# Graph attention behind a layer norm: float32 scores on row halves next to the context matmuls, and two projection banks

## The chip, the core and the metric

One core of a Trainium2 chip runs the kernel. TensorE (PE) does the matmuls, with its weight loads listed apart (PEld); VectorE (DVE), ScalarE (ACT) and GpSimd (POOL) do elementwise work; SyncE (SP) issues the DMAs. Each engine takes its instructions in order, and semaphores order the engines among each other. The metric is the device time of one launch in microseconds (us), the median of several runs.

## What is computed

128 graphs of 128 nodes with 384 features each. Per graph: layer norm and relu, three projections with biases, six heads of attention under the graph's adjacency mask, an output projection, and the residual.

```python
h = relu(layernorm(x))                      # 128 x 384 per graph
q, k, v = h @ Wq + bq, h @ Wk + bk, h @ Wv + bv
scores = einsum('hqd,hkd->hqk', q, k) / 8   # 6 heads of 64 features
probs = softmax(where(adj, scores, scores - 9e15))
ctx = einsum('hqk,hkd->hqd', probs, v)
out = x + ctx @ Wf + bf
```

## The kernel before

Everything is written out by hand, with one instruction stream per engine and semaphores between them. A step s stands for one graph, and the steps are software-pipelined: in step s the kernel transposes h of graph s+8, projects v of graph s+1, and works on scores, probabilities, context and output of graphs near s. The loop body holds eight steps; the steps ahead of it (from -11 to 3) and the last ones are unrolled.

The projections run in three passes of float32r matmuls: every operand is split into a high and a low part (ACT writes the high part, DVE the low one), and `three_passes` (L486 to L496) issues hi x hi, hi x lo and lo x hi for each of three chunks of 128 features, nine matmuls in all. q and k are projected for four graphs at once in six tiles of 128 features x 512 columns (`TILE`, numbered 0 to 5), spread over four steps as 1, 2, 2 and 1 tiles (`SHARE`). A step with two tiles is called a double step here, one with one tile a single step. v and the output are projected graph by graph (384 columns).

The scores (L498 to L518) are in three passes as well. `q_parts` holds q's two parts. `k_parts` holds k's two parts with the two heads of a chunk side by side, each with zeros in the other head's 64 rows. So one matmul with 128 x 128 stationary values of q and 256 moving columns of k gives two heads, and a graph takes 3 chunks x 3 passes = 9 matmuls. ACT (L455) and DVE (L692) write these parts: one instruction per part for a q tile, two of 64 rows for a k tile.

The context (L520 to L531) is in plain float32: per head 128 x 64 stationary values of v, 128 moving columns of the transposed probabilities, and the output in PSUM partitions 0 to 63 or 64 to 127 in turn. The trace shows two records for each float32 matmul. Transposes (L535 for h, L602 for the probabilities) are matmuls with a 128 x 128 operand, one record each.

PE's order of a step with tiles is v(s+1), context(s-1), the tiles, transposes of h(s+8), output(s-1), transposes of the probabilities(s), scores(s+1). Steps 124 to 128 have no tiles left and put scores(s+1) first. On DVE the mask and row maximum of graph s+1 (`mask_and_max`, L658, six instructions) stand near the end of a step, ahead of the row moments of graph s+11 (L643 to L648); ACT's six exponentials (`exps`, L436) follow the mask.

PSUM has eight banks: two for scores, two for the transposed probabilities, one each for the context, the transposes of h, `ps_v` and `ps_qk`. The last two serve v, the tiles and the output; which of them, and what each use waits for, is written out in `tile_bank`, `out_bank` and `tiles_before`. In the first steps some tiles go to the score and probability banks. Before the loop ACT and DVE also write the zeros of `k_parts` (`zero_k`).

Of the kernel before, what the change touches and what calls it, by code (L numbers as in the profile page):

```python
# [27 lines left out]
F32 = mybir.dt.float32  # L28
# [12 lines left out]
LEAD_X = 4  # L41
NORM_EPS = 1e-5
# [3 lines left out]
def bass_preln_graph_attention(nc, x, adj, Wq, bq, Wk, bk, Wv, bv, Wf, bf, out):  # L46
# [15 lines left out]
    HI_STEPS = sum(1 + kind for kind, _ in TILE)  # L62
# [6 lines left out]
    ZERO_AT = START + 7  # L69
    AFTER, END = FIRST + RING * LOOPS, B + 1  # L70

    with ExitStack() as ctx:
# [24 lines left out]
        HI, LO = range(2)  # L97
        q_parts = sb("q_parts", [P, 2, C, 2, GROUP * P], F32R)

        k_parts = sb("k_parts", [P, 2, 2, C, GROUP, 2, P], F32R)  # L100
# [4 lines left out]
        inv_sum = sb("inv_sum", [P, NH])  # L105

        pieces = (V_RING * H, NH * P, NH * P, NH * P, 2 * NH * P)
        shared = sb("shared", [P, sum(pieces)])
        w_raw = shared[:, 0:4 * C * H].rearrange("p (w c n) -> p w c n", w=4, c=C)  # L110
        views = [shared[:, sum(pieces[:i]):sum(pieces[:i + 1])] for i in range(5)]
        v_rows = views[0].rearrange("p (r n) -> p r n", r=V_RING)
        neg_scores, probs, probs_n = [v.rearrange("p (h n) -> p h n", h=NH) for v in views[1:4]]
        pT = views[4].rearrange("p (r h n) -> p r h n", r=2, h=NH)
# [9 lines left out]

        ps_sc = [psum(f"ps_sc{i}", [P, 512]) for i in range(2)]
# [4 lines left out]
        ps_v = psum("ps_v", [P, 512])  # L130

        ps_qk = psum("ps_qk", [P, 512])

# [20 lines left out]
        qk_hi_ready = sem("qk_hi_ready")  # L154
        qk_drained = sem("qk_drained")
        k_zeroed = sem("k_zeroed")
# [68 lines left out]
        def filled(it, s):  # L225

            return len(group_tiles(it, s)) > 0

        def tile_bank(it, s, place):  # L230

            if isinstance(it, int) and s == -3:
                return ps_sc[place]
            if isinstance(it, int) and s == -2:
                return ps_pT[:, place, :]
            return (ps_qk, ps_v)[place]

        def k_rows(e):

            return slice(e * D, e * D + D)

        def k_zeros(group, e):

            return k_parts[k_rows(e), group % 2, :, :, :, 1 - e, :].rearrange("p a c j n -> p (a c j) n")

        def zero_k(eng, group, e):

            to = k_zeros(group, e)
            ones_and_zeros = ident[k_rows(e), None, :].broadcast_to([D, to.shape[1], P])  # L250
            if e == 0:
                eng.tensor_scalar(to, ones_and_zeros, 0.0, None, ALU.mult).then_inc(k_zeroed, 1)
            else:
                eng.activation(to, ones_and_zeros, ACT.Copy, scale=0.0).then_inc(k_zeroed, 1)

        def tile_parts(it, s, t, part):

            kind, c = TILE[t]
            par = (s // GROUP + 1) % 2
            if kind == 0:  # L260
                return [(slice(0, P), q_parts[:, part, c, par, :].rearrange("p (j n) -> p j n", j=GROUP))]
            return [(k_rows(e), k_parts[k_rows(e), par, part, c, :, e, :]) for e in range(2)]

        def hi_count(it, s, t, n):

            return it * (2 * HI_STEPS) + ((s // GROUP + 1) * HI_STEPS + sum(1 + kind for kind, _ in TILE[:t]) + n)

        def head_scores(h):

            return ps_sc[h // 4][:, h % 4 * P:h % 4 * P + P]  # L270

        def out_bank(s):

            return ps_v if len(SHARE[s % GROUP]) == 1 and s < B - GROUP else ps_qk

        def tiles_before(it, s, place):

            s -= 1
            while len(SHARE[s % GROUP]) <= place:  # L280
                s -= 1
            made = s // GROUP * TILES + TILES + SHARE[s % GROUP][place] + 1
            if isinstance(it, int):
                return min(made, B // GROUP * TILES)
            return it * (2 * TILES) + made
# [4 lines left out]
        def _(sp):  # L290
# [52 lines left out]
            with sp.Fori(0, loops) as it:  # L343
                for s in range(RING):
                    store(it, s)
                    load_x(it, s + LEAD)
                    load_adj(it, s + LEAD_ADJ)
            for s in range(RING * loops, B):
                store(0, s)
                load_x(0, s + LEAD)  # L350
                load_adj(0, s + LEAD_ADJ)
            for i in range(O_RING):
                sp.wait_ge(out_stored[i], 16 * (B // O_RING))

        @block.gpsimd
        def _(pool):
# [38 lines left out]
            def normalise(it, s):  # L395
                if not inside(it, s):
                    return
                wait(pool, pT_ready, count(it, s))
                wait(pool, inv_ready, count(it, s, plus=1))
                pool.sem_inc(pool_passed)  # L400
                for h in range(NH):
                    last = pool.tensor_scalar(probs_n[:, h, :], probs[:, h, :], inv_sum[:, h:h + 1], 1.0,  # L402
                                              ALU.mult, ALU.mult)
# [11 lines left out]
        def _(act):  # L415
# [3 lines left out]
            zero_k(act, 0, 1)  # L419
# [10 lines left out]
            def exps(it, s):  # L430
                if not inside(it, s):
                    return
                wait(act, probs_ready, count(it, s))
                for h in range(NH):
                    wait(act, masked, count(it, s, NH, h + 1))
                    last = act.activation(probs[:, h, :], neg_scores[:, h, :], ACT.Exp,  # L436
# [10 lines left out]
            def drain_qk(it, s):  # L447

                for place, (t, number) in enumerate(group_tiles(it, s)):
# [4 lines left out]
                    for rows, to in tile_parts(it, s, t, HI):  # L454
# [323 lines left out]
```

## Time and profile before

| | us |
|---|---|
| median of 3 runs (lowest, highest) | 1235.53 (1234.49, 1237.51) |
| span of the profiled execution | 1232.4 |
| PE busy | 1208.4 (98%) |
| PE weight loads busy | 1057.9 (86%) |
| DVE busy | 842.2 (68%) |
| ACT busy | 759.1 (62%) |
| POOL busy | 542.8 (44%) |

How the rows further down are read. In the timeline a row gives the start (us from the span's start), the length, the engine, the line, what was written from what, the shape of the stationary operand (rows*columns), the output, and how many instructions were merged into the row; in brackets stands the idle time ahead of it and who ended it. A timeline of a single instant lists what was in flight then. The start of a matmul is when it was taken up: where it first had to wait for its weights or for the array, its length is longer than usual by that wait. In the table by stretch a row gives the stretch, its length, then busy us and instructions of PE, PEld, DVE, ACT and POOL, the granted clock of TensorE as a share of full speed, the DMA share and GB/s. A row of the list of groups gives line, engine, operation, shapes and count, then busy us and the mean length in ns, then idle time ahead and who ended it.

### The profile page before, as it was taken

How to read it: one execution, taken by the hardware profiler on the slowest of the kernel's cores; microseconds unless marked ns; L12 is line 12 of the kernel's file. 1: busy time of each engine (PE TensorE's matmuls, PEld its weight loads, DVE VectorE, ACT ScalarE, POOL GpSimd, SP SyncE). 2: the span in 40 equal slices, each digit the busy share in tenths (PEclk: the TensorE clock that was granted, in tenths of full speed). 3: DMA queues.
4: the chain of work that ended last, by engine and by line, in shares of the span. 5: the costliest groups of instructions: out<-in, count | busy, mean ns of one | idle time of the engine just before them, and what ended most of it. 6: DMA issues, size and time to landing. Idle time of an engine off the chain costs nothing.

```text
span 1232.4 us, 28007 instructions
## 1 busy us (share of the span) xinstructions
PE 1208.4 (98%) x7872; PEld 1057.9 (86%) x7872; DVE 842.2 (68%) x2982; ACT 759.1 (62%) x2216; POOL 542.8 (44%) x1287
## 2 busy tenths in 40 slices
PE   6899999999999999999999999999999999999997
PEld 5788888888888888888888888888888888888886
DVE  7677666667766766766676667677667666666663
ACT  8566666666666666665666656666566666666643
POOL 5544444444444454445444444444444444454332
PEclk9999999999999999999999999999999999999999
DMA  5111111111111111111111111111111111111000
GB/s 158 36 46 48 41 40 50 44 38 53 40 40 40 53 38 40 48 45 40 38 53 40 40 43 51 38 49 45 40 40 46 46 40 42 52 41 33 29 20 33
DMA packets 44186, 55.51 MB, mean 45 GB/s; under 512 B 5504, under 2 KB 44160, under 8 KB 44160
## 3 DMA queue, kind: packets, MB, share of 16 engines
q1 hardware_dynamic: 44160, 55.20, 14.1%
q8 instruction: 12, 0.20, 0.1%
q14 instruction: 14, 0.11, 0.0%
HBM read 30.02 MB, written 25.17 MB: 45 GB/s over the span
## 4 chain that ended last, share of the span: by engine, by line
PE 95%; DVE 1%; issue 0%; ACT 0%; POOL 0%; DVEq 0%; ACTq 0%; POOLq 0%
PE ps_v L494 34%; PE ps_qk L494 32%; PE ps_sc L511 11%; PE ps_ctx L523 8%; PE ps_pT L602 7%; PE ps_hT L535 3%; DVE shared L658 0%; DVE cT_lo L669 0%; DVE cT_hi L667 0%; ACT shared L436 0%; POOL shared L402 0%; ACT shared L462 0%; DVE k_parts L692 0%; ACT k_parts L455 0%; DVE out_rows L711 0%
## 5 line engine op out<-in xcount | busy, mean ns | idle before, releaser
L436 ACT ACTIVATE shared<-shared,neg_max 128x128 f32<-128x128 f32 x768 | 298.2, 389 | 102.9 <-DVE neg_max L658 97.1
L371 POOL TENSOR_TENSOR rstd<-var_eps,minus_half 128x1 f32<-128x1 f32 x128 | 75.3, 588 | 569.5 <-DVE var_eps L648 569.5
L402 POOL TENSOR_SCALAR shared<-shared,inv_sum 128x128 f32<-128x128 f32 x768 | 269.4, 371 | 59.0 <-DVE inv_sum L677 53.1
L658 DVE CUSTOM_DVE_ANT_0 shared<-ps_sc,mask 128x128 f32<-128x128 f32 x768 | 172.5, 287 | 74.3 <-issue 72.9
L462 ACT ACTIVATE shared<-ps_pT 128x768 f32<-128x768 f32 x128 | 104.0, 813 | 115.1 <-PE ps_pT L602 115.1
L511 PE MATMUL ps_sc<-k_parts,q_parts 128*128 128x256 f32 x1152 | 169.0, 291 | 3.6 <-DVE k_parts L692 1.9
L494 PE MATMUL ps_qk<-hT_hi,w_hi 128*128 128x512 f32 x378 | 162.9, 431 | 2.8 <-DVE hT_lo L683 2.8
L494 PE MATMUL ps_qk<-hT_lo,w_hi 128*128 128x512 f32 x378 | 151.9, 402 | 0.0
L511 PEld LDWEIGHTS ps_sc<-k_parts,q_parts 128*128 128x128 f32 x1152 | 145.0, 190 | 6.8 <-issue 2.1
L692 DVE SCALAR_TENSOR_TENSOR k_parts<-ps_v,bias_qk,k_parts 64x512 fp32r<-64x512 f32 x124 | 93.1, 751 | 84.1 <-ACT k_parts L455 83.2
L494 PE MATMUL ps_qk<-hT_hi,w_lo 128*128 128x512 f32 x378 | 150.3, 398 | 0.0
L692 DVE SCALAR_TENSOR_TENSOR q_parts<-ps_qk,bias_qk,q_parts 128x512 fp32r<-128x512 f32 x94 | 70.6, 751 | 110.6 <-ACT q_parts L455 110.6
L436 ACT ACTIVATION_READ_ACCUMULATOR shared<-shared,neg_max 128x1 f32 x768 | 143.5, 187 | 0.0
L455 ACT ACTIVATE k_parts<-ps_v,bias_qk 64x512 fp32r<-64x512 f32 x124 | 84.8, 684 | 89.0 <-PE ps_v L494 87.4
L455 ACT ACTIVATE q_parts<-ps_qk,bias_qk 128x512 fp32r<-128x512 f32 x94 | 64.6, 687 | 112.5 <-PE ps_qk L494 112.4
L393 POOL TENSOR_TENSOR x_bf<-x_in,bf_rows 128x384 f32<-128x384 f32 x128 | 128.9, 1007 | 10.0
L494 PE MATMUL ps_v<-w_hi,hT_hi 128*128 128x384 f32 x384 | 129.8, 338 | 0.0
L494 PE MATMUL ps_v<-w_lo,hT_hi 128*128 128x384 f32 x384 | 129.4, 337 | 0.0
L494 PE MATMUL ps_v<-w_hi,hT_lo 128*128 128x384 f32 x384 | 129.3, 337 | 0.0
L523 PE MATMUL ps_ctx<-shared 128*64 128x128 f32 x1536 | 112.1, 281 | 2.0 <-ACT shared L462 2.0
L523 PEld LDWEIGHTS ps_ctx<-shared 128*64 128x64 f32 x1536 | 81.3, 136 | 33.5 <-issue 33.1
L602 PE MATMUL ps_pT<-ident,shared 128*128 128x128 f32 x768 | 104.6, 272 | 1.7 <-POOL shared L402 1.7
(81 smaller groups left out, 2499.2 us busy)
## 6 DMA issues: line engine op xcount, KB each, us to landing
x_in<-in_x_dram SPq DMA_DIRECT2D x128, 192.0 KB, 2.4
out_dram<-out_rows SPq DMA_DIRECT2D x128, 192.0 KB, 1.9
adj_in<-in_adj_dram SPq DMA_DIRECT2D x32, 64.0 KB, 2.0
shared<-in_L_gnn_Wq_dram SPq DMA_DIRECT2D x1, 576.0 KB, 5.7
shared<-in_L_gnn_Wk_dram SPq DMA_DIRECT2D x1, 576.0 KB, 7.2
shared<-in_L_gnn_Wv_dram SPq DMA_DIRECT2D x1, 576.0 KB, 6.9
shared<-in_L_gnn_Wf_dram SPq DMA_DIRECT2D x1, 576.0 KB, 7.8
bv_rows<-in_L_gnn_bv_dram SPq DMA_DIRECT2D x1, 192.0 KB, 6.5
```

The source lines that it names most:

```text
L371: pool.tensor_tensor(rstd[:, r, :], var_eps[:, r, :], minus_half[:], ALU.pow).then_inc(rstd_done, 1)
L393: pool.tensor_tensor(x_bf[:, s % RING, :], x_in[:, s % RING, :], bf_rows[:], ALU.add).then_inc(x_bf_ready, 1)
L402: last = pool.tensor_scalar(probs_n[:, h, :], probs[:, h, :], inv_sum[:, h:h + 1], 1.0, ALU.mult, ALU.mult)
L436: last = act.activation(probs[:, h, :], neg_scores[:, h, :], ACT.Exp, bias=neg_max[:, h:h + 1], scale=-1.0, accum_out=row_sum[:, h:h + 1])
L455: act.activation(to, tile_bank(it, s, place)[rows, :].rearrange("p (j n) -> p j n", j=GROUP), ACT.Identity, bias=bias_qk[rows, kind * C + ...
L462: act.activation(pT[:, s % 2, :, :].rearrange("p (b h) n -> p b (h n)", b=2), ps_pT[:, :, 0:HALF * P], ACT.Copy).then_inc(pT_drained, 1)
L494: last = pe.matmul(o, lhsT, rhs, start=(n == 0), stop=(n == 3 * C - 1))
L511: last = pe.matmul(o, q_parts[:, a, c, g % 2, j:j + P], k_parts[:, g % 2, b, c, s % GROUP, :, :], start=(n == 0), stop=(n == 2))
L523: last = pe.matmul(ps_ctx[o:o + D, (h // 2) * P:(h // 2 + 1) * P], v_rows[:, s % V_RING, h * D:(h + 1) * D], pT[:, s % 2, h, :], start=Tru ...
L602: last = pe.transpose(ps_pT[:, h // HALF, c:c + P], probs_n[:, h, :], ident[:])
L658: dve.tensor_tensor_reduce(neg_scores[:, h, :], head_scores(h), mask[:, s % 2, :], -ROOT, 3.0e38, ALU.add, ALU.min, neg_max[:, h:h + 1]).t ...
L692: last = dve.scalar_tensor_tensor(to, tile_bank(it, s, place)[rows, :].rearrange("p (j n) -> p j n", j=GROUP), bias_qk[rows, kind * C + c: ...
```

## The change

- **Scores.** `q_parts` and `k_parts` give way to one float32 tensor `qk_T`, written by one ACT instruction per tile (128 rows, 512 columns). DVE's `qk_to_lo`, the zeros and `zero_k` are gone. A head's score is one float32 matmul: 64 rows of q (128 columns) stationary, 64 rows of k (128 columns) moving. Heads 2c and 2c+1 lie in rows 0 to 63 and 64 to 127 and write to the two score banks in turn.
- **Order.** Every step has the same order on PE: scores(s), context(s-2), tiles, v(s+1), transposes of h(s+8), transposes of the probabilities(s-1), output(s-2). Context and output thus lie one step further behind, and there is one more step at the end. `probs`, `probs_n` and `inv_sum` get two buffers.
- **Banks.** The tiles, v and the output use two banks strictly in turn (`ps_mm0`, `ps_mm1`); each use waits until the one two places before it was read out (`wait_bank`). The special banks of the first steps are gone.
- **DVE.** Each step: mask and maximum(s), split of the context(s-2), v's drain, reciprocal, low part of h, residual(s-2), row moments(s+11).
- **ACT.** Each step: exponentials(s), drains of the tiles, high part of h, copy of the transposed probabilities(s-1), layer norm(s+9).
- **SP.** Each step loads x and adj before it waits for and stores the output; before, it stored first.
- The loaded weights, v, the scores and the probabilities have tensors of their own in place of one shared one.

```diff
-        ps_v = psum("ps_v", [P, 512])
-        ps_qk = psum("ps_qk", [P, 512])
+        ps_mm = [psum(f"ps_mm{i}", [P, 512]) for i in range(2)]
...
+        USES = [[("tile", place) for place in range(len(SHARE[i]))] + [("v", 0), ("out", 0)] for i in range(GROUP)]
+        BEFORE = [sum(len(u) for u in USES[:i]) for i in range(GROUP)]
+        def bank(s, use):
+            return ps_mm[(BEFORE[s % GROUP] + USES[s % GROUP].index(use)) % 2]
+        def wait_bank(eng, it, s, use):
+            order = [(t, u) for t in range(s - GROUP, s + 1) for u in USES[t % GROUP]]
+            order = order[:order.index((s, use))][::-1][1::2]
+            for t, u in order:
+                if isinstance(it, int) and (t < -GROUP or not made(it, t, u)):
+                    continue
+                if u[0] == "tile":
+                    wait(eng, qk_drained, group_tiles(it, t)[u[1]][1] + 1)
+                elif u[0] == "v":
+                    wait(eng, v_drained, count(it, t + LEAD_V, plus=1))
+                else:
+                    wait(eng, out_ready, count(it, t - LEAD_C, plus=1))
+                return
...
+            return ps_sc[h % 2][:, h // 2 * P:h // 2 * P + P]
...
-                    for rows, to in tile_parts(it, s, t, HI):
-                        act.activation(to, tile_bank(it, s, place)[rows, :].rearrange("p (j n) -> p j n", j=GROUP),
-                                       ACT.Identity, bias=bias_qk[rows, kind * C + c:kind * C + c + 1]).then_inc(qk_hi_ready, 1)
+                    act.activation(tile_rows(s, t), bank(s, ("tile", place))[:, :], ACT.Identity,
+                                   bias=bias_qk[:, kind * C + c:kind * C + c + 1]).then_inc(qk_drained, 1)
...
-                    o = ps_sc[c // 2][:, c % 2 * 2 * P:(c % 2 + 1) * 2 * P]
-                    for n, (a, b) in enumerate(((HI, HI), (HI, LO), (LO, HI))):
-                        last = pe.matmul(o, q_parts[:, a, c, g % 2, j:j + P], k_parts[:, g % 2, b, c, s % GROUP, :, :],
-                                         start=(n == 0), stop=(n == 2))
+                    for e in range(2):
+                        rows = slice(e * D, e * D + D)
+                        last = pe.matmul(head_scores(2 * c + e), qk_T[rows, 0, g % 2, c, j:j + P],
+                                         qk_T[rows, 1, g % 2, c, j:j + P], start=True, stop=True)
```

What stands in a row on PE inside the loop. Before, at the end of a double step and into the next (`shared` is the probabilities' tensor here):

```order
L602 MATMUL ps_pT<-ident,shared 128x128 [waits probs_ready,pT_drained]
L602 MATMUL ps_pT<-ident,shared 128x128 x5
L194 REGISTER_ALU
L511 MATMUL ps_sc0<-k_parts,q_parts 128x256 [waits masked]
L511 MATMUL ps_sc0<-k_parts,q_parts 128x256 x5
L511 MATMUL ps_sc1<-k_parts,q_parts 128x256 x3
L194 REGISTER_ALU [waits out_ready,v_drained]
L194 REGISTER_ALU [waits qk_drained]
L494 MATMUL ps_v<-w_hi,hT_hi 128x384 [waits hT_split]
```

Now, at the start of a double step:

```order
L474 MATMUL ps_sc0<-qk_T 128x128 [waits masked]
L474 MATMUL ps_sc1<-qk_T 128x128
L474 MATMUL ps_sc0<-qk_T 128x128
L474 MATMUL ps_sc1<-qk_T 128x128
L474 MATMUL ps_sc0<-qk_T 128x128
L474 MATMUL ps_sc1<-qk_T 128x128
L486 MATMUL ps_ctx<-pT,v_rows 64x128 [waits pT_drained,cT_split,v_drained]
L486 MATMUL ps_ctx<-pT,v_rows 64x128 x5
L459 MATMUL ps_mm1<-hT_hi,w_hi 128x512 [waits v_drained]
```

The scores moved from behind the transposes to the front of the step, their nine matmuls became six of 128 columns on two banks in turn, and the context's six follow them with no projection between.

On DVE inside the loop, before, in a single step up to the mask of the next graph (L692 is the low part of a k tile):

```order
L703 TENSOR_TENSOR shared<-ps_v,bv_rows 128x384 [waits v_ready]
L677 RECIPROCAL inv_sum<-row_sum 128x6 [waits exp_done]
L667 CAST cT_hi<-ps_ctx 128x384 [waits ctx_ready]
L669 TENSOR_TENSOR cT_lo<-ps_ctx,cT_hi 128x384 [waits cT_hi_ready]
L194 REGISTER_ALU
L692 SCALAR_TENSOR_TENSOR k_parts<-ps_qk,bias_qk,k_parts 64x4x128 [waits qk_hi_ready]
L194 REGISTER_ALU
L692 SCALAR_TENSOR_TENSOR k_parts<-ps_qk,bias_qk,k_parts 64x4x128 [waits qk_hi_ready]
L711 TENSOR_TENSOR out_rows<-ps_v,x_bf 128x384 [waits proj_ready,out_stored2,x_bf_ready]
L683 TENSOR_TENSOR hT_lo<-ps_hT,hT_hi 128x3x128 [waits hT_hi_ready]
L658 ISA shared,neg_max<-ps_sc0,mask 128x128 [waits mask_ready,scores_ready]
```

Now, from the context's split of one step to the mask of the next:

```order
L595 CAST cT_hi<-ps_ctx 128x384 [waits ctx_ready]
L597 TENSOR_TENSOR cT_lo<-ps_ctx,cT_hi 128x384 [waits cT_hi_ready]
L186 REGISTER_ALU
L620 TENSOR_TENSOR v_rows<-ps_mm0,bv_rows 128x384 [waits v_ready]
L605 RECIPROCAL inv_sum<-row_sum 128x6 [waits exp_done]
L611 TENSOR_TENSOR hT_lo<-ps_hT,hT_hi 128x3x128 [waits hT_hi_ready]
L628 TENSOR_TENSOR out_rows<-ps_mm1,x_bf 128x384 [waits proj_ready,out_stored1,x_bf_ready]
L571 BN_STATS bn<-x_in 128x6 [waits x_loaded2,norm_ready]
L186 REGISTER_ALU
L574 BN_AGGR mean_var<-bn 128x2 [waits bn_done]
L576 TENSOR_SCALAR var_eps<-mean_var 128x1 [waits moments]
L586 ISA neg_scores,neg_max<-ps_sc0,mask 128x128 [waits mask_ready,scores_ready]
```

The low parts of q and k are gone. The residual, which waits for the output projection at the very end of PE's step, and the row moments of graph s+11 now stand between that wait and the mask of the next graph.

## Rows read from the trace of the kernel before

**Rows 1.** The page: busy time of the engines, and the chain by line.

```profile
PE 1208.4 (98%) x7872; PEld 1057.9 (86%) x7872; DVE 842.2 (68%) x2982; ACT 759.1 (62%) x2216; POOL 542.8 (44%) x1287
PE ps_v L494 34%; PE ps_qk L494 32%; PE ps_sc L511 11%; PE ps_ctx L523 8%; PE ps_pT L602 7%; PE ps_hT L535 3%; DVE shared L658 0%; DVE cT_lo L669 0%; DVE cT_hi L667 0%; ACT shared L436 0%; POOL shared L402 0%; ACT shared L462 0%; DVE k_parts L692 0%; ACT k_parts L455 0%; DVE out_rows L711 0%
```

**Rows 2.** Table by stretch: a double step, two single steps, a group of four.

```profile
605.55:615.94 10.39, 10.39 (x68) 9.06 (x67) 7.06 (x24) 6.38 (x18) 4.18 (x10) 1.00 0.12 38
...
626.33:634.75 8.42, 8.42 (x60) 7.41 (x59) 6.31 (x23) 5.70 (x17) 4.19 (x10) 1.00 0.14 47
634.75:643.04 8.29, 8.29 (x59) 7.37 (x58) 5.56 (x22) 4.90 (x16) 4.19 (x10) 1.00 0.16 47
605.55:643.04 37.49, 37.49 (x248) 32.90 (x247) 25.99 (x93) 23.37 (x69) 16.75 (x40) 1.00 0.14 44
```

**Rows 3.** Timeline of PE: scores, first and last of v, context, matmuls of two tiles.

```profile
604.39 1.32 PE L511 MATMUL ps_sc<-k_parts,q_parts 128*128 128x256 f32 x9
605.55 0.34 PE L494 MATMUL ps_v<-w_hi,hT_hi 128*128 128x384 f32 x1
...
606.94 0.34 PE L494 MATMUL ps_v<-w_hi,hT_lo 128*128 128x384 f32 x1
607.21 0.88 PE L523 MATMUL ps_ctx<-shared 128*64 128x128 f32 x12
608.02 0.50 PE L494 MATMUL ps_qk<-hT_hi,w_hi 128*128 128x512 f32 x1
608.36 0.39 PE L494 MATMUL ps_qk<-hT_hi,w_lo 128*128 128x512 f32 x1
...
610.23 0.39 PE L494 MATMUL ps_v<-hT_hi,w_hi 128*128 128x512 f32 x1
```

**Rows 4.** Single instants of PE and PEld: at 604.10, 607.25 (two rows) and 607.40.

```profile
603.93 0.38 PE L602 MATMUL ps_pT<-ident,shared 128*128 128x128 f32 x2
607.21 0.33 PE L523 MATMUL ps_ctx<-shared 128*64 128x128 f32 x2
607.21 0.14 PEld L523 LDWEIGHTS ps_ctx<-shared 128*64 128x64 f32 x2 [0.25 <-issue]
607.21 0.44 PE L523 MATMUL ps_ctx<-shared 128*64 128x128 f32 x4
```

**Rows 5.** The list of groups: context matmuls, and ACT's drain of a tile.

```profile
L523 PE MATMUL ps_ctx<-shared 128*64 128x128 f32 x1536 | 112.1, 281 | 2.0 <-ACT shared L462 2.0
L455 ACT ACTIVATE q_parts<-ps_qk,bias_qk 128x512 fp32r<-128x512 f32 x94 | 64.6, 687 | 112.5 <-PE ps_qk L494 112.4
```

**Rows 6.** Timeline of PE and DVE around the scores of a group's first graph.

```profile
633.57 1.34 PE L511 MATMUL ps_sc<-k_parts,q_parts 128*128 128x256 f32 x9
...
631.93 1.51 DVE L692 SCALAR_TENSOR_TENSOR k_parts<-ps_qk,bias_qk,k_parts 64x512 fp32r<-64x512 f32 x2 [1.25 <-ACT k_parts L455]
```

**Rows 7.** The start: timeline of PE, and a stretch at the lower clock.

```profile
32.97 1.31 PE L511 MATMUL ps_sc<-k_parts,q_parts 128*128 128x256 f32 x9 [1.92 <-DVE k_parts L692]
...
42.55 0.87 PE L602 MATMUL ps_pT<-ident,shared 128*128 128x128 f32 x6 [1.67 <-POOL shared L402]
...
34.40:37.70 3.30, 3.30 (x9) 2.56 (x8) 3.04 (x16) 2.89 (x13) 0.73 (x1) 0.50 0.20 62
```

**Rows 8.** The end: timeline of PE in the last steps.

```profile
1197.74 1.33 PE L511 MATMUL ps_sc<-k_parts,q_parts 128*128 128x256 f32 x9 [1.59 <-DVE neg_max L658]
...
1220.15 0.41 PE L494 MATMUL ps_qk<-w_hi,cT_hi 128*128 128x384 f32 x1 [1.33 <-DVE cT_lo L669]
```

**Rows 9.** Timelines of DVE and ACT: mask, moments, v's drain; exponentials, layer norm.

```profile
605.89 0.29 DVE L658 CUSTOM_DVE_ANT_0 shared<-ps_sc,mask 128x128 f32<-128x128 f32 x1 [0.77 <-issue]
...
607.16 0.56 DVE L643 BATCH_NORM_STATS2 bn<-x_in 128x6 f32<-128x384 f32 x1
...
608.19 0.56 DVE L703 TENSOR_TENSOR shared<-ps_v,bv_rows 128x384 f32<-128x384 f32 x1
...
606.23 0.40 ACT L436 ACTIVATE shared<-shared,neg_max 128x128 f32<-128x128 f32 x1 [0.74 <-DVE neg_max L658]
...
608.56 0.69 ACT L427 ACTIVATE h_rows<-x_in,shift,rstd 128x384 f32<-128x384 f32 x1
```

More of the change, by code:

```diff
@@ L41 @@
 LEAD_X = 4
+LEAD_C = 2
 NORM_EPS = 1e-5
@@ L104, in bass_preln_graph_attention @@
         row_sum = sb("row_sum", [P, NH])
[L105 to L114, printed above, removed]
+        inv_sum = sb("inv_sum", [P, 2, NH])
+        w_raw = sb("w_raw", [P, 4, C, H])
+        v_rows = sb("v_rows", [P, V_RING, H])
+        neg_scores = sb("neg_scores", [P, NH, P])
+        probs = sb("probs", [P, 2, NH, P])
+        probs_n = sb("probs_n", [P, 2, NH, P])
+        pT = sb("pT", [P, 2, NH, P])
         cT_hi = sb("cT_hi", [P, 2, C, P], F32R)
@@ L223, in hT_bank @@
             return ps_ctx if isinstance(it, int) and s < LEAD_H and s % 2 else ps_hT
[L225 to L256, printed above, removed]
-            kind, c = TILE[t]
[L259 to L262, printed above, removed]
@@ new lines, in bass_preln_graph_attention, with made @@
+        BEFORE = [sum(len(u) for u in USES[:i]) for i in range(GROUP)]
+        PER_GROUP = sum(len(u) for u in USES)
+        assert PER_GROUP % 2 == 0
+        def bank(s, use):
+            return ps_mm[(BEFORE[s % GROUP] + USES[s % GROUP].index(use)) % 2]
+        def made(it, s, use):
+            if not isinstance(it, int):
+                return True
+            if use[0] == "tile":
+                return len(group_tiles(it, s)) > 0
+            return inside(it, s + LEAD_V if use[0] == "v" else s - LEAD_C)
@@ L397, in normalise @@
                     return
-                wait(pool, pT_ready, count(it, s))
+                wait(pool, pT_ready, count(it, s, plus=-1))
                 wait(pool, inv_ready, count(it, s, plus=1))
@@ L432, in exps @@
                     return
-                wait(act, probs_ready, count(it, s))
+                wait(act, probs_ready, count(it, s, plus=-1))
                 for h in range(NH):
                     wait(act, masked, count(it, s, NH, h + 1))
-                    last = act.activation(probs[:, h, :], neg_scores[:, h, :], ACT.Exp,
+                    last = act.activation(probs[:, s % 2, h, :], neg_scores[:, h, :], ACT.Exp,
                                           bias=neg_max[:, h:h + 1], scale=-1.0, accum_out=row_sum[:, h:h + 1])
@@ L561, in project_qk @@
                         wait(pe, hT_split, count(it, g * GROUP, plus=GROUP))
-                    if not isinstance(it, int) or s >= 0:
-                        if place:
-                            wait(pe, v_drained, count(it, s + LEAD_V, plus=1))
-                        else:
-                            wait(pe, qk_drained, tiles_before(it, s, 0))
-                            wait(pe, out_ready, count(it, s - 1))
-                    elif s == -1:
-                        wait(pe, qk_drained, 1)
+                    wait_bank(pe, it, s, ("tile", place))
                     i, m = (W_Q, W_K)[TILE[t][0]], TILE[t][1]
@@ L573, in project_qk @@
                     cols = slice(m * P, (m + 1) * P)
-                    three_passes(tile_bank(it, s, place)[:, :],
+                    three_passes(bank(s, ("tile", place))[:, :],
                                  lambda c: hT_hi[:, c, slots, :], lambda c: hT_lo[:, c, slots, :],
@@ L583, in project_out @@
                     pe.wait_ge(w_lo_ready, W_F + 1)
-                tiles = group_tiles(it, s + 1)
-                if out_bank(s + 1) is ps_v and inside(it, s + 1 + LEAD_V):
-                    wait(pe, v_drained, count(it, s + 1 + LEAD_V, plus=1))
-                elif tiles:
-                    wait(pe, qk_drained, tiles[0][1] + 1)
-                wait(pe, out_ready, count(it, s))
+                wait_bank(pe, it, s + LEAD_C, ("out", 0))
                 wait(pe, cT_split, count(it, s, plus=1))
                 r = s % 2
-                three_passes(out_bank(s + 1)[:, 0:H], lambda c: cT_hi[:, r, c, :], lambda c: cT_lo[:, r, c, :],
+                three_passes(bank(s + LEAD_C, ("out", 0))[:, 0:H], lambda c: cT_hi[:, r, c, :], lambda c: cT_lo[:, r, c, :],
                              lambda c: w_hi[:, W_F, c, :], lambda c: w_lo[:, W_F, c, :]).then_inc(proj_ready, 1)
```

135 lines of the change are left out of this document (31 added, 104 removed).

## The prediction, made before the changed kernel was run

> **What bounds the kernel now.** I read the page first: PE is busy for 1208.4 of 1232.4 us, and the chain that ended last runs almost wholly through its lines, 34% and 32% in the projections, 11% in the scores, 8% in the context [rows 1]. The table by stretch says the same of the steady part: in a group of four graphs, 37.49 us, PE is busy throughout at the full clock (1.00), while DVE has 25.99 and ACT 23.37 us of work [rows 2]. So time comes or goes where PE's stages get shorter or longer, or where PE starts to wait; what DVE and ACT lose in work is worth nothing by itself. Then I read PE's timeline stage by stage.
>
> *Scores now.* Nine matmuls are taken up from 604.39 on, the last one a length (0.28) before the row's end, at 605.43, and v follows at 605.55 [rows 3]: a slot of 0.12 each, **1.08 us** a graph. They use the full array like v and the tiles, with nothing lost at either side.
>
> *Context now.* At 607.25 two context matmuls are in flight, both taken up at 607.21, and their two weight loads were in flight together; at 607.40 there are four [rows 4]. Twelve records span 0.88 us and the last lasts about 0.27, so the last pair starts at 607.82: six pairs, one each (607.82 - 607.26) / 5 = 0.11 us, **0.65 us**. The two column halves work at once. Around it lies a cost. v's last matmul starts at 606.94 and holds the array for one slot, (606.94 - 605.55) / 8 = 0.17, to 607.11; the context's first pair is taken up at 607.21 and is 0.05 longer than the later ones (0.33, mean 0.28), so it streams from 607.26. Entry: 0.15. The last pair frees the array at 607.93; the first tile matmul is taken up at 608.02 and is 0.11 longer than its neighbour (0.50 against 0.39), so it streams from 608.13 [rows 3, 4]. Exit: 0.20. I read both as one drain of 0.10 plus an uncovered weight load: 0.05 for 64 columns, 0.10 for 128. A context block is 1.0 us for 0.65 us of streaming.
>
> In words of its own: the Trainium skill (TensorEngine Tiling (Array Packing), Key Properties) says that changing the tiling mode drains TensorE; the 0.10 at either side of the context agrees.
>
> **The change part by part.**
>
> *Scores.* A float32 matmul of 128 x 128 with 128 moving columns runs nowhere before. The nearest rows: the float32 transposes, same size, one record, with starts 0.11 apart (two within 603.93 and 604.31, each 0.27 long) [rows 4], and the context, two records a head on half arrays. Six heads are twelve records. Between these rows lie the two ends. If the row halves work at once as the column halves do, twelve records take six slots, 0.65 us. If they don't, 12 x 0.108 = 1.30 us. I take the first: heads alternate between the halves as the context's do, the two operands of a half come from other partitions than those of the other half, and the outputs go to two banks in turn.
>
> The block now precedes the context. Entry with 128 columns to load, 0.10 + 0.10 = 0.20; scores 0.65; row to column halves, a drain and a 64-column load, 0.15; context 0.65; exit 0.20. Together 1.85, against 1.08 + 1.00 = 2.08 before: -0.23, and I take -0.21 for rounding against me, times 128 = **-27 us**. Ends: both blocks with their own full entry and exit (1.05 + 1.00) give about 0; no cost at all between the blocks and no longer entry give 0.65 - 1.08 + 0.06 = -0.37, -47 us.
>
> *A wait that goes.* The scores of a group's first graph need the sixth tile's low part. DVE ends it at 631.93 + 1.51 = 633.44, and the scores start at 633.57 [rows 6]; that step takes 8.42 us, its neighbour with the same work 8.29 [rows 2]. With one ACT drain instead, the tile is ready almost 3 us before it is needed (drained at 5.2 in a step of about 8, below). 31 x 0.13 = **-4 us**.
>
> *DVE and ACT.* DVE loses the low parts of q and k, ACT one of two drains per k tile. Both lie off PE's path: nothing.
>
> *New waits in the steady part.* I followed one double step with T = 0 where the scores stream. The previous output projection ends about then; DVE's residual starts near 0.2 and takes 0.56, the moments 608.19 - 607.16 = 1.03, so the mask starts at 1.8, not at 1.0 as the scores alone would allow (0.54 for the last pair plus 605.89 - 605.43 = 0.46). The first exponential follows 0.34 later (606.23 - 605.89), all six take 608.56 - 606.23 = 2.33, so ACT is free for the first tile at 4.5 and has drained it at 5.2 (0.69) [rows 3, 5, 9]. PE: scores and context to 1.65, two tiles of nine slots of 0.234 (610.23 - 608.36, over 8) to 5.85; v then needs the first tile's bank, free since 5.3. It doesn't wait, by 0.5 us. In a single step the output, at 6.3, needs the same drain. The second tile's bank (ready 6.1, drained 6.8) is needed by the output at 8.4. The context's split follows the mask at 3.1, done at 4.2; the output needs it at 6.3 or later. The probabilities have a whole step more than before. So I cost these at nothing; the cover of the tightest is 0.5 us of PE work.
>
> *DMA.* Each load of x now stands behind the previous graph's store, whose data are ready a step later than before. It is issued about 1 us into a step and is read by the moments at the next step's start, 8 us on; before, loads landed in 2.4 us. Nothing.
>
> *Start.* PE waits 1.92 us for the last k part and 1.67 for the first probabilities, and runs 3.30 us at clock 0.50, after the first of these waits, which costs half of it [rows 7]: 5.2 us. All three should go. With two banks, though, the first steps bring their own wait: v of graph 2 needs tile 1's bank, which ACT drains only behind the second exponentials, about 2 us. **-3 us** (0 to -5).
>
> *End.* Before, PE waits for the mask (1.59), for the copied probabilities and for the split (1.33) in the last steps [rows 8]. One step more of distance covers most, but one step is added, with a chain of copy, context, split and output of the last graph that nothing covers. **-2 us** (-5 to +3).
>
> Sum: 1232.4 - 27 - 4 - 3 - 2 = 1196.4. The median of the runs lies 3.1 above the profiled span (1235.53 - 1232.4), so 1199.5, **1200 us**. Own range: 1180 (scores -47) to 1227 (scores 0).
>
> **The rivals.**
>
> *A. The row halves don't work at once.* Twelve slots for the scores in place of six: +0.65 x 128 = +83 us, 1200 + 83 = **1283**, slower by 3.8%. Place: the six `ps_sc` matmuls of each graph. For it: nothing before uses row halves; the 64-column loads of the context would fit into its slots even one after the other (12 x 0.05 = 0.6), while twelve 128-column loads at 0.10 would not fit into 0.65 and would take 1.2. Against it: the context's first two loads were taken up together and its first two matmuls began together. It decides from 0.21 us over six slots on, that is once about a third of the records fail to overlap.
>
> The same result comes from a load that can't hide behind a matmul on its own half: each record then holds its half for 0.10 + 0.108, and a graph takes about 1.25. The transposes speak against that, 128-column loads at 0.11 a record. The Trainium skill has such a rule (TensorE: Matmul & The Clock Gate, What overlaps and what doesn't): a weight load overlaps matmuls in flight only where the row group differs. By it the sum would end near A.
>
> *B. ACT's order makes PE wait.* The tile's drain stands behind six exponentials, these behind a mask that stands behind residual and moments. If the mask starts 1 us later than I have it, v waits 0.5 us in each of 64 double steps: +32, **1232**, no change. For it: the margin is 0.5 us in 10. Against it: DVE is busy for 25.99 of 37.49 us even before the change.
>
> *C. Switching eats the gain.* Two drains and loads each, as above: **1227**.
>
> **How the numbers follow.** A measurement of this kernel can tell about 0.3% (3.7 us) from no change. Chances: the forecast 0.56, A 0.28, B 0.08, C 0.05, something unforeseen 0.03. Faster by over 0.3%: the forecast, C and a part of B, 0.62. Within: 0.07, most of B. Slower: A, a little of B and the unforeseen, 0.31. The likeliest case's own range is 1180 to 1227. It holds little over half, so the range reaches to A with room for its terms: 1180 to 1290.
>
> **What would show it.** In the timeline after: the row of twelve `ps_sc` records spans about 0.8 to 0.9 us (A: 1.4 or more), and a single instant has two of them in flight that started together; the stretch of a group is near 36.5 us (A: 39.1); the mean granted clock stays near 1.00; v's first matmul in a double step follows its tile by one slot (B: a gap, with ACT `qk_T` as releaser); no idle time ahead of the first scores. Wrong would be the switch costs, if the gap between scores and context is not 0.15.

## The result, and the profile after

The changed kernel takes **1199.78 us** (1199.52 to 1200.04) against 1235.64 in the same comparison: a ratio of 0.9709 (95% interval 0.9696 to 0.9723), 2.9% faster. Its profiled span is 1198.0 us against 1232.4.

The page after, with the lines that answer to [rows 1] and the clock of the 40 slices:

```profile
PE 1177.9 (98%) x8256; PEld 1022.0 (85%) x8256; DVE 639.9 (53%) x2692; ACT 676.9 (57%) x2118; POOL 542.0 (45%) x1287
PEclk9999999999999999999999999999999999999999
PE ps_mm L459 69%; PE ps_sc L474 9%; PE ps_ctx L486 9%; PE ps_pT L546 7%; PE ps_hT L498 3%; ACT probs L407 0%; ACT h_rows L398 0%; DMA x_in<-in_x_dram 0%; ACT w_hi L445 0%; DVE neg_scores L586 0%; DVE cT_lo L597 0%; DVE cT_hi L595 0%; PE ps_ctx L498 0%; DVE w_lo L646 0%; ACT qk_T L425 0%
```

PE is as full as before, with 30 us less to do. DVE lost 202 us of work and ACT 82; of that only what PE had waited for (the k parts) can show in the time. The table by stretch, two single steps, a double step, and a group (columns as in [rows 2]):

```profile
608.11:616.22 8.11, 8.11 (x61) 7.13 (x61) 4.95 (x21) 4.89 (x16) 4.20 (x11) 1.00 0.15 49
616.22:624.33 8.11, 8.11 (x62) 7.13 (x61) 4.96 (x21) 4.90 (x16) 4.18 (x11) 1.00 0.16 49
...
634.54:644.75 10.21, 10.21 (x71) 8.82 (x70) 4.96 (x21) 5.58 (x17) 4.18 (x11) 1.00 0.14 45
608.11:644.75 36.64, 36.64 (x260) 31.88 (x259) 19.82 (x84) 20.95 (x66) 16.75 (x41) 1.00 0.14 45
```

A double step went from 10.39 to 10.21 us, single steps from 8.29 and 8.42 to 8.11: 0.18 in each, and 0.13 more in the one that waited for the sixth tile. A group takes 0.85 us less. PE's timeline around the two blocks, the answer to [rows 3]:

```profile
607.84 0.33 PE L459 MATMUL ps_mm<-w_hi,cT_lo 128*128 128x384 f32 x1
608.11 0.94 PE L474 MATMUL ps_sc<-qk_T 64*128 64x128 f32 x12
608.98 0.88 PE L486 MATMUL ps_ctx<-pT,v_rows 128*64 128x128 f32 x12
609.78 0.51 PE L459 MATMUL ps_mm<-hT_hi,w_hi 128*128 128x512 f32 x1
610.12 0.40 PE L459 MATMUL ps_mm<-hT_hi,w_lo 128*128 128x512 f32 x1
```

And the instants 608.30 (two rows) and 608.35, the answer to [rows 4]:

```profile
608.11 0.38 PE L474 MATMUL ps_sc<-qk_T 64*128 64x128 f32 x2
608.21 0.19 PEld L474 LDWEIGHTS ps_sc<-qk_T 64*128 64x128 f32 x2
608.11 0.49 PE L474 MATMUL ps_sc<-qk_T 64*128 64x128 f32 x4
```

Two matmuls are taken up at 608.11, and two weight loads at 608.21 that are in flight together. The pair is in flight alone at 608.30; the next has joined at 608.35. The last output matmul holds the array to 607.84 + 0.17 = 608.01. The first pair is 0.10 longer than a usual record (0.37 against 0.27), so it streams from 608.21: entry 0.20. Twelve records span 0.94 us: the last pair starts at 608.77 and ends 0.11 later. The context streams from 608.98 + 0.05 = 609.03: a switch of 0.15. The first tile matmul is 0.11 longer than the next: it streams from 609.89. From 608.01 to 609.89 are 1.88 us, where the forecast had 1.85.

### The profile page after: what moved, and what is told of

It is laid out like the page before. It is cut to its first block, busy times and chain, and to the rows that moved or that the text cites. A ratio compares the mean times of both kernels' runs of the same rounds, so it can differ in the third digit from the quotient of the medians.

```text
span 1198.0 us, 27935 instructions
## 1 busy us (share of the span) xinstructions
PE 1177.9 (98%) x8256; PEld 1022.0 (85%) x8256; DVE 639.9 (53%) x2692; ACT 676.9 (57%) x2118; POOL 542.0 (45%) x1287
## 4 chain that ended last, share of the span: by engine, by line
PE 97%; ACT 1%; DVE 1%; issue 0%; DMA 0%; POOL 0%; DVEq 0%; POOLq 0%; ACTq 0%
PE ps_mm L459 69%; PE ps_sc L474 9%; PE ps_ctx L486 9%; PE ps_pT L546 7%; PE ps_hT L498 3%; ACT probs L407 0%; ACT h_rows L398 0%; DMA x_in<-in_x_dram 0%; ACT w_hi L445 0%; DVE neg_scores L586 0%; DVE cT_lo L597 0%; DVE cT_hi L595 0%; PE ps_ctx L498 0%; DVE w_lo L646 0%; ACT qk_T L425 0%
## 5 line engine op out<-in xcount | busy, mean ns | idle before, releaser
L374 POOL TENSOR_SCALAR probs_n<-probs,inv_sum 128x128 f32<-128x128 f32 x768 | 271.3, 377 | 582.1 <-DVE inv_sum L605 474.8
L407 ACT ACTIVATE probs<-neg_scores,neg_max 128x128 f32<-128x128 f32 x768 | 298.4, 390 | 284.0 <-DVE neg_max L586 284.0
L459 PE MATMUL ps_mm<-hT_hi,w_hi 128*128 128x512 f32 x576 | 241.0, 418 | 2.2 <-DVE hT_lo L611 2.2
L459 PE MATMUL ps_mm<-hT_lo,w_hi 128*128 128x512 f32 x576 | 229.3, 398 | 0.0
L459 PE MATMUL ps_mm<-hT_hi,w_lo 128*128 128x512 f32 x576 | 227.5, 395 | 0.0
L586 DVE CUSTOM_DVE_ANT_0 neg_scores<-ps_sc,mask 128x128 f32<-128x128 f32 x768 | 172.4, 287 | 15.4 <-issue 7.3
L407 ACT ACTIVATION_READ_ACCUMULATOR probs<-neg_scores,neg_max 128x1 f32 x768 | 143.9, 187 | 0.0
L459 PE MATMUL ps_mm<-w_hi,cT_hi 128*128 128x384 f32 x384 | 139.9, 364 | 2.7 <-DVE cT_lo L597 2.7
L459 PE MATMUL ps_mm<-w_hi,hT_hi 128*128 128x384 f32 x384 | 130.6, 340 | 1.5 <-ACT qk_T L425 1.5
L459 PE MATMUL ps_mm<-w_lo,hT_hi 128*128 128x384 f32 x384 | 130.5, 340 | 0.0
```

What stands on the lines that cost most here:

```text
L374: last = pool.tensor_scalar(probs_n[:, s % 2, h, :], probs[:, s % 2, h, :], inv_sum[:, s % 2, h:h + 1], 1.0, ALU.mult, ALU.mult)
L407: last = act.activation(probs[:, s % 2, h, :], neg_scores[:, h, :], ACT.Exp, bias=neg_max[:, h:h + 1], scale=-1.0, accum_out=row_sum[:, h: ...
L459: last = pe.matmul(o, lhsT, rhs, start=(n == 0), stop=(n == 3 * C - 1))
L586: dve.tensor_tensor_reduce(neg_scores[:, h, :], head_scores(h), mask[:, s % 2, :], -ROOT, 3.0e38, ALU.add, ALU.min, neg_max[:, h:h + 1]).t ...
```

## The experiments

All times are medians beside runs of the kernel before on the same chip (1235.3 to 1235.7 us there).

### One row half for all scores

```diff
-                        rows = slice(e * D, e * D + D)
+                        rows = slice(0, D)
```

> The changed kernel with all six score matmuls on rows 0 to 63 (so the scores of the odd heads are computed from the even heads' features; the rest is as it was). Same count, same sizes, same banks in turn; only the other row half stays empty. Theory (the two row halves work at once, and this is where the new scores are cheap): twelve records take twelve slots of 0.11 us in place of six, +0.66 us a graph, 1200 + 128 x 0.66 = about 1284. Rival (it is the size or type of the matmuls that makes them cheap, not the halves): no change, 1200.

Measured: **1283.39 us**, ratio to before 1.0387 (1.0369 to 1.0404). PE's timeline:

```profile
609.63 1.60 PE L474 MATMUL ps_sc<-qk_T 64*128 64x128 f32 x12
611.16 0.88 PE L486 MATMUL ps_ctx<-pT,v_rows 128*64 128x128 f32 x12
```

The twelve records span 1.60 us, not 0.94: 0.66 more. With nothing changed but the half, the change would have been slower than the kernel before by 3.9%. The gain rests on the two halves at work together, and rival A had its price right (1283).

### The same matmuls, half by half

```diff
-                for c in range(C):
-                    for e in range(2):
+                for e in range(2):
+                    for c in range(C):
```

> The changed kernel with the same six score matmuls in another order: heads 0, 2, 4 (rows 0 to 63), then heads 1, 3, 5 (rows 64 to 127). Theory (matmuls start in program order, so only neighbours on different halves can run together): at most one pair at the border overlaps, about eleven slots in place of six, 1200 + 128 x 5 x 0.11 = about 1270. Rival (the array picks a matmul for a free half out of its queue whatever the order): 1200.

Measured: **1238.03 us**, 1.0015 (1.0006 to 1.0025). Neither expectation. The block, and what was in flight at 605.40 and at 605.50:

```profile
605.16 1.26 PE L474 MATMUL ps_sc<-qk_T 64*128 64x128 f32 x12
...
605.16 0.49 PE L474 MATMUL ps_sc<-qk_T 64*128 64x128 f32 x2
605.16 0.70 PE L474 MATMUL ps_sc<-qk_T 64*128 64x128 f32 x4
```

The block is 1.26 us long, 0.32 more than in the changed kernel, three slots: nine in all. At 605.40 the two records in flight are one behind the other (0.49 for two records, against 0.38 for a pair that starts together). At 605.48 there were still two, at 605.50 there are four: two were taken up within 0.02 us, where two records of one half lie 0.11 apart. So the fourth is the other half's first. It was taken up when three of the first half's six had begun and three still waited; its weight load (0.10) was not hidden, so it streamed beside the first half's fourth, and nine slots come out. So the order of the matmuls costs 38 us, more than the whole gain, but not what strict program order would cost.

### Heads 0, 2, 1, 3, 4, 5

```diff
-                for c in range(C):
-                    for e in range(2):
+                for h in (0, 2, 1, 3, 4, 5):
```

> The changed kernel with the score matmuls in the order of heads 0, 2, 1, 3, 4, 5. 
Measured: **1200.84 us**, 0.9723 (0.9707 to 0.9739), against 1199.78 for the changed kernel. The block, and what was in flight at 608.45, in its first slots:

```profile
608.37 0.95 PE L474 MATMUL ps_sc<-qk_T 64*128 64x128 f32 x12
...
608.37 0.39 PE L474 MATMUL ps_sc<-qk_T 64*128 64x128 f32 x2
```

Two records began together at 608.37 (0.39 for both), though heads 0 and 2, on the same half, stand first with four records. The block is as long as in the changed kernel (0.95 against 0.94). The arrival theory, eight slots and up to 1228, falls, and so does strict order (1242); the last rival holds (1200). Both orders fit one picture: a record can begin ahead of up to three earlier ones that wait for the other half. Here three stand ahead of the second half's first record once head 0's first has begun, and it begins at once; half by half, it begins when three are left. How many it could pass at most was not tried beyond this.

The Trainium skill (TensorE: Matmul & The Clock Gate, What overlaps and what doesn't) says that matmuls start and end in program order. The rows of these two runs differ from that, and they decide here. The same section of the Trainium skill has a weight load overlap matmuls in flight only where the row group differs; on one half alone, twelve loads and twelve records took slots of 0.11 us (1.60 - 0.27 = 1.33 us, less 0.10 ahead, over eleven), so a load of 128 columns hid behind a matmul on its own half.

### The context apart from the scores

```diff
-                context(it, s - LEAD_C)
                 project_qk(it, s)
+                context(it, s - LEAD_C)
```

> The changed kernel with the context moved from behind the scores to behind the tiles, so that full-array matmuls stand between the two. Theory (each change of the array's division costs a drain and an uncovered weight load): the scores get an exit of their own (0.21) and the context an entry (0.15) in place of the one switch of 0.15 between them, +0.21 us a graph, 1200 + 27 = about 1227. Rival (the switches cost nothing that other work doesn't hide, and the scores' shorter streaming is the whole gain): 1200.

Measured: **1221.96 us**, 0.9892 (0.9876 to 0.9909). The stretch of a group:

```profile
598.33:635.68 37.35, 37.35 (x259) 31.48 (x258) 20.19 (x84) 20.96 (x66) 16.81 (x41) 1.00 0.14 44
```

37.35 against 36.64 is 0.18 a graph, where 0.21 was expected: 22 of the 36 us hang on the context's place behind the scores.

### The float32 scores alone, in the kernel before

```diff
-        q_parts = sb("q_parts", [P, 2, C, 2, GROUP * P], F32R)
-        k_parts = sb("k_parts", [P, 2, 2, C, GROUP, 2, P], F32R)
+        qk_T = sb("qk_T", [P, 2, 2, C, GROUP * P])
...
-                    qk_to_lo(it, s)
...
+                    for e in range(2):
+                        rows = slice(e * D, e * D + D)
+                        last = pe.matmul(head_scores(2 * c + e), qk_T[rows, 0, g % 2, c, j:j + P],
+                                         qk_T[rows, 1, g % 2, c, j:j + P], start=True, stop=True)
```

> The kernel before with the float32 scores alone: one tensor for q and k, six score matmuls on row halves and two banks in turn, no low parts of q and k, no zeros; the order of every engine, the banks of the projections and the lead of the context stay as they were. Theory: the block costs an entry of 0.19, 0.67 of streaming and an exit of 0.21, 1.07 us against 1.08, so nothing in the steady part but the wait for the sixth tile's low part (4 us) and the wait and the slow stretch at the start (3.5 us): 1235.6 - 7 = about 1228. Rival (the scores alone are the gain, order and banks are not needed): about 1205.

Measured: **1225.59 us**, 0.9921 (0.9905 to 0.9938).

```profile
599.91:637.23 37.32, 37.32 (x260) 31.66 (x259) 19.19 (x85) 20.99 (x66) 17.07 (x41) 1.00 0.14 44
...
610.29 0.94 PE L503 MATMUL ps_sc<-qk_T 64*128 64x128 f32 x12
611.16 0.44 PE L488 MATMUL ps_v<-w_hi,hT_hi 128*128 128x384 f32 x1
```

A group takes 37.32 us, 0.17 less than before, and 0.13 of that is the wait for the sixth tile. The block itself gains 0.01 a graph: what it saves in streaming it pays back in its entry and exit. 31 groups give 5.3 us; the rest of this run's 10 us lies outside the steady part, at the start and the end, and was not divided further.

### The context behind the scores with the old lead

On top of the last run:

```diff
+                    context(it, s - 1)
                     project_v(it, s + LEAD_V)
-                    context(it, s - 1)
                     project_qk(it, s)
```

> The run with the float32 scores alone in the kernel before, and one more edit: in steps with tiles the context of graph s-1 stands ahead of v, so it follows the scores directly, as in the changed kernel, but with the old lead of one step. Theory: one switch in place of exit and entry gives 0.21 us a graph, 27 us; but ScalarE ends its copy of the transposed probabilities 0.81 us after it starts, at 611.20 in the trace of that run, and the context could start at 611.16, so it waits some 0.1 to 0.15 us for the copy: 1225.6 - 27 + 16 = about 1215. Rival (without the additional step the wait eats the whole gain): 1225 or more. Other rival (the lead doesn't matter): 1199.

Measured: **1228.09 us**, 0.9944 (0.9926 to 0.9962): no gain from the move (2.5 us more than without it, with intervals that overlap). The stretch of a group, PE, and ACT:

```profile
612.59:649.95 37.36, 36.87 (x261) 32.04 (x260) 19.34 (x86) 21.00 (x66) 16.93 (x40) 1.00 0.14 44
...
612.59 0.94 PE L503 MATMUL ps_sc<-qk_T 64*128 64x128 f32 x12
613.65 0.88 PE L515 MATMUL ps_ctx<-shared 128*64 128x128 f32 x12
...
612.70 0.81 ACT L458 ACTIVATE shared<-ps_pT 128x768 f32<-128x768 f32 x1 [1.48 <-PE ps_pT L594]
```

From the scores to the context are 1.06 us, against 0.87 in the changed kernel. ACT's copy of the transposed probabilities ends at 613.51, and the context is taken up 0.14 later. The wait is 0.19 us a graph, as much as the adjacency gives; I had expected 0.1 to 0.15: the copy ends 0.05 after the context could start (613.46), near the 0.04 counted, but I took the time from its end to PE's start too short. A group takes 37.36 us against 37.32 without the move. The first rival holds: in this kernel the adjacency pays only with the additional step.

### SyncE's old order

```diff
-                    load_x(it, s + LEAD)
-                    load_adj(it, s + LEAD_ADJ)
                     store(it, s)
+                    load_x(it, s + LEAD)
+                    load_adj(it, s + LEAD_ADJ)
```

> The changed kernel with SyncE's order of the kernel before: each step's store ahead of the loads. Theory (loads have almost a step of room in either order): 1200, the same. Rival (the store's wait holds up the loads of x and so the moments): 2 us or more longer or shorter.

Measured: **1536.1 us**, 1.2422 (1.2391 to 1.2453). The theory was wrong by 336 us. The rival named the mechanism, the store's wait holding up the loads and so the moments, and gave only a lower bound of 2 us for its price. Of the waits, DVE's timeline, and SyncE's:

```profile
DVE bn L571 <- DMA x_in<-in_x_dram: 387.1, 118, 4.3
PE ps_mm L459 <- ACT qk_T L425: 267.5, 116, 3.5
...
600.83 0.56 DVE L628 TENSOR_TENSOR out_rows<-ps_mm,x_bf 128x384 f32<-128x384 f32 x1 [1.67 <-PE ps_mm L459]
604.90 0.56 DVE L571 BATCH_NORM_STATS2 bn<-x_in 128x6 f32<-128x384 f32 x1 [3.51 <-DMA x_in<-in_x_dram]
...
601.59 0.36 SPq L292 DMA_DIRECT2D out_dram<-out_rows  x1
602.39 0.33 SPq L275 DMA_DIRECT2D x_in<-in_x_dram  x1
```

With the store first, the load of x for graph s+13 is issued only when the residual of graph s is written. With the context two steps behind, the very next instruction on DVE is the moments of graph s+13. It waits 3.51 us for a load that was issued at 602.39, 1.0 us after the residual, and behind it stand the mask, the exponentials, the tile's drain and with it PE. PE also lost its full clock at times (a mean of 0.962 in this profile against 1.000), so a part of the 336 us is work at the lower level; how much was not worked out. I had counted the load's room as it is with the loads first, for either order. The swap of three lines is a condition of the change: without it the changed kernel is 24% slower than the one before. That it is the longer lead which makes it one is read from these rows; the swap was not tried with the old lead.

### A later mask

```diff
+                if not isinstance(it, int) or s >= 4:
+                    for i in range(3):
+                        dve.bn_stats(scratch[:, i, :], bv_rows[:, :])
                 mask_and_max(it, s)
```

With one such instruction:

> The changed kernel with one more instruction of 0.48 us a step on VectorE ahead of the mask (its result is not used), from the fifth graph on. The trace of the changed kernel shows the first tile of a double step drained at 629.47 and the bank wanted by v at 630.19, so there is about 0.65 us of cover. Theory: 0.48 us fit in, 1200. Rival (VectorE, ScalarE or the drain already bound the step): up to 128 x 0.48 = 61 us more.

Measured: **1200.23 us**, 0.9715 (0.9700 to 0.9730). It fits in.

With three:

> As the run before, with three such instructions, 1.44 us a step. Theory: double steps lose 1.44 - 0.65 = 0.8 us (64 of them, 51 us), single steps, where the output wants the same bank at about 6.3 us against a drain at 5.1, lose about 0.3 (64 of them, 19 us): about 1270, with TensorE waiting for ScalarE's drain of a tile. Rival (the cover is much larger than the two rows say): 1200.

Measured: **1252.06 us**, 1.0135 (1.0120 to 1.0151). Two single steps and a double one, eight steps in this run and in the changed kernel, and the wait:

```profile
603.04:611.63 8.59, 8.34 (x61) 7.13 (x61) 6.24 (x24) 4.67 (x16) 4.47 (x12) 1.00 0.14 46
611.63:622.43 10.80, 10.45 (x70) 8.72 (x69) 6.25 (x24) 5.48 (x17) 3.87 (x10) 1.00 0.11 36
633.27:641.44 8.17, 8.17 (x61) 7.15 (x60) 6.24 (x24) 4.70 (x16) 4.26 (x11) 1.00 0.15 48
603.04:679.49 76.45, 74.72 (x519) 63.43 (x518) 49.94 (x192) 40.60 (x132) 33.64 (x81) 1.00 0.13 43
...
608.11:681.39 73.28, 73.28 (x518) 63.76 (x517) 39.63 (x168) 41.91 (x132) 33.51 (x81) 1.00 0.14 45
...
PE ps_mm L459 <- ACT qk_T L425: 1.5, 1, 1.5
PE ps_mm L460 <- ACT qk_T L426: 25.6, 71, 1.5
```

The first of the two rows of waits is the changed kernel's, the second this run's. The place is as expected, PE behind ACT's drain of a tile; the last row holds 25.6 of the 52 us, the rest is in no single row. The sum was forecast as 70. The double step shown loses 0.59, not 0.8. Of the four single steps among the eight, one loses 0.48 and the others under 0.1, where 0.3 was forecast for each; the eight together lose 3.17, 0.40 a step. So rival B is a real mechanism, and the cover lies between 0.48 and 1.44 us a step.

### ACT's first steps

```diff
+                early = isinstance(it, int) and s < 0
+                ahead = isinstance(it, int) and s == 1
+                if early:
+                    layer_norm(it, s + LEAD_N)
+                if ahead:
+                    drain_qk(it, s, (0,))
                 exps(it, s)
-                drain_qk(it, s)
+                drain_qk(it, s, (1,) if ahead else (0, 1))
                 hT_to_hi(it, s + LEAD_H)
                 drain_pT(it, s - 1)
-                layer_norm(it, s + LEAD_N)
+                if not early:
+                    layer_norm(it, s + LEAD_N)
```

> The changed kernel with two edits in ScalarE's first steps alone: before graph 0's step the layer norm stands first in each step as it did in the kernel before, and in the step of graph 1 the first tile's drain stands ahead of the exponentials. Theory: the first tile starts 2.1 us earlier (13.6 as before the change, not 15.7), and v of graph 2 no longer waits 1.5 us: 1200 - 3.6 = about 1196.5. Rival (the later start is the loads' and ends elsewhere): 1200.

Measured: **1196.87 us**, 0.9689 (0.9676 to 0.9702), the fastest of all. PE's first tile matmul, before the change, after it, and in this run:

```profile
13.61 0.80 PE L494 MATMUL ps_qk<-hT_hi,w_hi 128*128 128x512 f32 x1 [2.82 <-DVE hT_lo L683]
```

```profile
15.74 0.80 PE L459 MATMUL ps_mm<-hT_hi,w_hi 128*128 128x512 f32 x1 [1.95 <-DVE hT_lo L611]
45.39 0.44 PE L459 MATMUL ps_mm<-w_hi,hT_hi 128*128 128x384 f32 x1 [1.45 <-ACT qk_T L425]
```

```profile
13.78 0.80 PE L468 MATMUL ps_mm<-hT_hi,w_hi 128*128 128x512 f32 x1 [3.19 <-DVE hT_lo L620]
```

The late start is ACT's order: with the layer norm behind the high part of the previous graph's h, the first graphs go one behind the other through ACT and PE. 1.96 us come back at the first tile, and the 1.45 us wait of graph 2's v no longer shows: 2.9 us in all by the medians, where 3.6 was forecast. The two edits were not run apart.

## Why the prediction was right, and where it wasn't

1. **The bound.** PE was full before and is full after. Right; of the 284 us of DVE and ACT work that went, only the waits of points 4 and 6 show.
2. **The scores on row halves.** The chosen end of the range, six slots, held: 0.11 us a slot. The other end was a real case (1283.39 measured for one half, 1283 forecast). The choice rested on the two column halves of the context, as no row before showed row halves: it was a bet that came out, and one half alone shows that the sign hung on it. The forecast's best case (-47 us, 1180) adds 0.06 a graph for which it names no row; 0.65 - 1.08 alone is -0.43, or -55 us.
3. **Switches.** Entry 0.20, between the blocks 0.15, exit 0.21, as summed; both blocks 1.88 against 1.85. But a step lost 0.18 us, not 0.21: 128 x 0.18 = 23 us in place of 27. The two blocks give 0.20 (2.08 - 1.88); the other 0.02 lies in hundredths between other stages and was not followed up.
4. **The wait for the sixth tile.** 0.13 us a group, as forecast; the run with the scores alone shows it by itself.
5. **New waits in the steady part.** None, as forecast. The mask starts at 626.13, 1.7 us after the scores of its step stream from 624.43 (1.8 forecast). The cover of 0.5 us was not too large: 0.48 fit in, and three times that did not.
6. **Start, -3.** The step that missed is the order of ACT in the first steps. The two waits and the slow stretch went, 5.2 us, and the wait for tile 1's bank came (1.45, forecast about 2). Not seen was the layer norm's new place, which costs about 2 us at the first tile. Net about -1.5. PE's clock stayed full in the stretch that was slow before:

```profile
34.40:37.70 3.30, 3.30 (x16) 2.90 (x17) 3.06 (x13) 1.67 (x4) 1.94 (x2) 1.00 0.22 62
```

7. **End, -2.** Mis-sized: over 5. PE's waits in the last steps, before and after:

```profile
PE ps_qk L494 <- DVE cT_lo L669: 3.3, 5, 1.3
PE ps_ctx L523 <- ACT shared L462: 2.0, 2, 1.0
PE ps_sc L511 <- DVE neg_max L658: 1.6, 1, 1.6
```

```profile
PE ps_mm L459 <- DVE cT_lo L597: 2.7, 3, 1.3
PE ps_pT L546 <- POOL probs_n L374: 0.3, 1, 0.3
```

Eight waits, 6.9 us in all, became four of 3.0. And the last output ran at the lower clock before, in slots of 0.32, and at the full clock after, in 0.17: 1.3 us for its nine matmuls. Two of its rows and the stretch with its clock, before and after:

```profile
1226.26 0.52 PE L494 MATMUL ps_qk<-w_lo,cT_hi 128*128 128x384 f32 x1
1226.58 0.52 PE L494 MATMUL ps_qk<-w_hi,cT_lo 128*128 128x384 f32 x1
...
1226.26:1228.82 2.56, 2.56 (x9) 2.25 (x8) 0.00 (x0) 0.00 (x0) 0.00 (x0) 0.50 0.00 0
```

```profile
1193.41 0.33 PE L459 MATMUL ps_mm<-w_lo,cT_hi 128*128 128x384 f32 x1
1193.58 0.34 PE L459 MATMUL ps_mm<-w_hi,cT_lo 128*128 128x384 f32 x1
...
1193.41:1194.79 1.38, 1.38 (x9) 1.23 (x8) 0.00 (x0) 0.00 (x0) 0.00 (x0) 1.00 0.00 0
```

The sum: -23 - 4 - 1.5 - 5.2 = -33.7, against -34.4 in the spans; 0.7 us has no place. The forecast's -36 came out near it because the misses of points 3, 6 and 7 in part cancel. The last digit of the 1200 was luck too. The forecast added 3.1 us to its span, as the profiled execution before was quicker than the median; in the runs of either kernel the time lies 1.8 us above the span of the same execution. So the span missed by 1.6 us (1198.0 against 1196.4) and the addition by 1.3 the other way.

8. **DMA, nothing.** Right for the change as it stands, and thin as an argument: it did not say that the loads' place ahead of the store is what makes it so. The load is issued 2.2 us into a step (610.28, with scores from 608.11), not 1, and the moments that need it start 6.6 us later, at 616.91.

By parts, the 36 us are 10 for the scores alone, about 22 for the context's place, which needs the longer lead, and about 4 for the rest, which was not taken apart.

## What to carry to other kernels

Matmuls of 64 rows ran at twice the rate here when they were spread over both row halves and stood close to alternating in the program; three heads of one half in a row cost 38 us, two cost nothing. Each half wrote to a bank of its own in all these orders, so one bank for both was not tried. Price such a block with its entry and exit, and put it next to another block that divides the array, since the switches can cost as much as the streaming saves. When a stage moves a step back, go through every queue that waits for it, SyncE's too: a store ahead of a load turned this change's gain of 3% into a loss of 24%. Where a few rows decide the sign, forecast the other end as a time, and test it with the smallest edit.

## What the runs showed of the hardware that was not expected

- A float32 matmul's first record on one half began ahead of three earlier records that waited for the other half (heads 0, 2, 1, 3, 4, 5: no loss); with more in front of it, it began only when three were left (half by half: nine slots in place of six, 38 us). So PE takes its instructions in order, as said at the top, only up to this.
- Two weight loads of 128 columns on different row halves were in flight together (two rows of 0.19 us, both taken up at 608.21), and the pair's slot of 0.11 us is no longer than that of a single record in the run with one half. A float32 matmul has two such records. The forecast had chosen this; no row before showed it for 128 columns.
